# Attention block with mixture of experts on one core: rank products moved to the logits' step, rotary multiply ahead of the output multiply, small products behind the values, row bias added in the attention stage

**Trace summary.** The page is one execution under the profiler, slowest core; times in us unless marked ns, Lnnn a source line. Parts: engine busy times, 40 slices in busy tenths (PEclk is TensorE's granted clock), DMA queues, the critical chain, the costliest instruction groups (busy, mean ns, idle before and its releaser), DMA issues. The chain is left out here.

```text
span 1236.4 us, 38713 instructions
## 1 busy us (share of the span) xinstructions
PE 965.5 (78%) x14451; PEld 715.5 (58%) x14466; DVE 784.4 (63%) x2693; ACT 609.8 (49%) x1963; POOL 494.6 (40%) x484
## 2 busy tenths in 40 slices
PE   3669899898898988889887159999887778666752
PEld 3436666666666666666666048888655455445542
DVE  5477778777787777778775327776554436434644
ACT  4547677777777777677675023333342213212300
POOL 2346267373764827557332400000077777300000
PEclk8689999999999999999999569999996767677765
DMA  8536011020211201112000364444211212100000
GB/s 227 178 102 179 10 65 66 34 74 27 74 56 44 74 25 65 55 49 72 21 19 17 88 214 134 130 137 134 84 53 52 58 54 56 39 8 8 11 12 19
DMA packets 97560, 87.30 MB, mean 71 GB/s; under 512 B 14944, under 2 KB 79072, under 8 KB 97376
## 3 DMA queue, kind: packets, MB, share of 16 engines
q1 hardware_dynamic: 82896, 59.66, 15.5%
q0 software_dynamic: 9296, 20.99, 5.6%
q10 hardware_dynamic: 5184, 4.19, 1.1%
HBM read 34.45 MB, written 29.36 MB: 52 GB/s over the span
## 5 line engine op out<-in xcount | busy, mean ns | idle before, releaser
L807 ACT ACTIVATE prob<-prob,negmx 128x257 f32<-128x257 f32 (+1 forms) x512 | 242.3, 477 | 33.3 <-DVE negmx L706 31.3
L706 DVE CUSTOM_DVE_ANT_0 prob<-ps,window,nsink 128x256 f32<-128x256 f32 (+1 forms) x512 | 196.4, 441 | 0.9 <-PE ps L606 0.9
L896 POOL DMA_INDIRECT slots_x<-h,slot x128 | 125.9, 983 | 176.3 <-DVE slot L753 151.7
L404 POOL TENSOR_TENSOR swapped<-swapped,rope_sin 128x512 f32<-128x512 f32 x80 | 104.4, 1307 | 120.1 <-DMA swapped<-raw 119.8
L1398 POOL DMA_INDIRECT weu<-slots_y,slot_y x64 | 64.3, 1004 | 207.4 <-issue 207.4
L606 PE MATMUL ps<-qk 64*128 64x256 f32 (+1 forms) x1024 | 132.9, 379 | 4.6 <-PEq L442 4.2
L673 PE MATMUL ps<-probT,v 128*64 128x256 f32 x896 | 124.9, 394 | 0.7 <-DVE yT L788 0.7
L788 DVE TENSOR_TENSOR yT<-ps,yT 128x256 f32<-128x256 f32 x128 | 54.4, 425 | 100.7 <-ACT yT L859 100.4
L374 PE MATMUL ps<-hTs,wqk 128*128 128x512 f32 x160 | 91.1, 658 | 30.8 <-DVE qk L412 23.2
L606 PEld LDWEIGHTS ps<-qk 64*128 64x128 f32 x1024 | 84.0, 189 | 31.6 <-issue 19.0
L1125 PE MATMUL ps<-vn,At 32*32 32x8 f32 x4096 | 51.0, 198 | 60.4 <-issue 59.3
(11 more groups left out here) (217 smaller groups left out, 1960.6 us busy)
## 6 DMA issues: line engine op xcount, KB each, us to landing
swapped<-raw SPq DMA_DIRECT2D x160, 128.0 KB, 2.0
xblk<-slots_x SPq DMA_DIRECT2D x160, 64.0 KB, 1.9
slots_y<-yblk SPq DMA_DIRECT2D x40, 256.0 KB, 2.2
weu<-in_W_up SPq DMA_DIRECT2D x8, 512.0 KB, 4.3
acc<-in_x SPq DMA_DIRECT2D x4, 512.0 KB, 7.7
xT_kept<-xT SPq DMA_DIRECT2D x4, 512.0 KB, 3.6
slots_x<-zero POOLq DMA_DIRECT2D x4, 512.0 KB, 6.4
x_biased<-xb SPq DMA_DIRECT2D x4, 512.0 KB, 3.6
```

Source lines behind the costliest of these rows:

```text
L404: nc.gpsimd.tensor_tensor(m.swapped[:, r % RING, :], m.swapped[:, r % RING, :], m.rope_sin[:], ALU.mult).then_inc(s["sin_ready"], 1)
L706: nc.vector.tensor_tensor_reduce(out=m.prob[:, u % 4, j, 1 + w0:1 + W], in0=S[u % 2][:, j, w0:W], in1=m.window[:, w0:W], scale=-(float(DH) ...
L807: nc.scalar.activation(m.prob[:, u % 4, j, w0:W + 1], m.prob[:, u % 4, j, 1 + w0:W + 2], ACT.Exp, bias=m.negmx[:, u % 2, j:j + 1], scale=-1.0,
L896: pool.indirect_dma_start(a["slots_x"][:, :], slots, m.h2[:, sent, :], None).then_inc(m.rows_sent, 16)
```

**Timings so far.**

- median of 3 runs: 1235.91 us (1232.9 to 1243.65)
- profiled execution: 1238.44 us, span 1236.4 us
- TensorE busy: 965.5 us, 78% of the span
- VectorE busy: 784.4 us, 63%
- ScalarE busy: 609.8 us, 49%
- GpSimd busy: 494.6 us, 40%
- mean granted TensorE clock: 0.881

**Computes.**

```python
xn = _layernorm(x, axis=-1)
x = x + _L0_attn_ref(xn, ...) + _L0_ffn_ref(xn, ...)
...
def _L0_ffn_ref(x, ...):          # H=16 heads, KV=4, DH=64, E=32 experts, TOPK=4, window 128
    h = _rmsnorm(x, attn_norm_w)
    qkv = h @ qkv_w + qkv_b
    ...
    q = _apply_rope(q, sin, cos)
    k = _apply_rope(k, sin, cos)
    ...
    attn = jnp.exp(logits - denom_log)          # windowed, causal, with a sink per head
    y = jnp.einsum('bhqk,bhkd->bhqd', attn, v)
    x = x + (y @ proj_w + proj_b)
    h2 = _rmsnorm(x, ffn_norm_w).reshape(Bx * Tx, Dx)
    glogits = h2 @ gate_w + gate_b
    topv, topi = jax.lax.top_k(glogits, TOPK)
    ...
    return x + y2.reshape(Bx, Tx, Dx)           # y2: the chosen experts, weighted
```

**Patch.** The normalised rows go to memory without the bias, straight from their tile, and GpSimd adds the bias in attention, one row at a time, instead of in `start`. The factor `gt_own` in `gates_and_first` is made by ScalarE in four parts instead of by VectorE in one, and two exponentials there move to the end. In attention the counts move two steps earlier, into the step in which the next tile's logits are made; VectorE runs the rotary multiply ahead of the multiply of yT; and in steps without a preparation the small products stand behind the values.

```diff
 # start
@@ sync
+                sp.wait_ge(s["xn_ready"], NB * (b + 1))
+                sp.dma_start(a["xn"][:, ...], m.xs[:, b % 2, :, :]...).then_inc(s[f"xn_out_{b % 2}"], 16)
                 sp.wait_ge(s["xT_ready"], b + 1)
                 sp.dma_start(a["xT"][...], m.xT2[:, b % 2, :]).then_inc(...)
-                sp.wait_ge(s["biased"], b + 1)
-                sp.dma_start(a["x_biased"][...], m.xb[:, b % 2, :, :]...).then_inc(s["biased_out"], 16)
@@ gpsimd
-            pool.wait_ge(m.weights_loaded, 16 * len(list(weight_loads(m, a))))
+            pool.wait_ge(s["zeroed"], 1)
             for b in range(TURNS):
-                pool.wait_ge(s["xn_ready"], NB * (b + 1))
-                if b >= 2:
-                    pool.wait_ge(s["biased_out"], 16 * b)
-                nc.gpsimd.tensor_tensor(m.xb[...], m.xs[...], bc(m.projb[:, None, :], [P, NB, D]), ALU.add).then_inc(s["biased"], 1)
...
+                pool.wait_ge(s["xn_ready"], NB * b + 1)
                 pool.dma_start(a["slots_x"][...], bc(m.zero[:, None, :], [P, rest, D])).then_inc(m.slots_cleared, 16)
@@ vector, centred(b)
-                    dve.wait_ge(s["biased"], b - 1)
+                    dve.wait_ge(s[f"xn_out_{b % 2}"], 16 * (b // 2))
 # gates_and_first
@@ vector
-                nc.vector.tensor_tensor(m.gt_own[:], bc(m.gt[:]...), bc(m.chunk[...]), ALU.mult).then_inc(s["own_ready"], 1)
@@ scalar
+                    act.activation(m.gt_own[:, :, c, :], m.gt[:]..., ACT.Copy, scale=m.chunk[:, c:c + 1]).then_inc(s["own_ready"], 1)
 # attention
     def counts(st):
-        q, k = divmod(st - 14, 4)
+        q, k = divmod(st - 12, 4)
@@ tensor, small_products (the counts in columns E to 3E, beside the logits)
-                            pe.matmul(m.ps[:, PT_A, 0:E], m.before_bf[:], ...)
-                            pe.matmul(m.ps[:, PT_A, E:2 * E], m.ones_bf[:], ...)
+                            pe.matmul(m.ps[:, PT_A, E:2 * E], m.before_bf[:], ...)
+                            pe.matmul(m.ps[:, PT_A, 2 * E:3 * E], m.ones_bf[:], ...)
@@ tensor, step
                         if prep_step(st) is not None:
                             prepare(prep_step(st))
-                        small_products(st)
+                            small_products(st)
                         if 1 <= st <= U:
                             values(st - 1)
+                        if prep_step(st) is None:
+                            small_products(st)
@@ vector, step (behind the masks)
-                        if counted is not None:
-                            count(counted)
                         if k == 3:
                             ... logit ...
+                        if counted is not None:
+                            count(counted)
+                        if prep_step(st) is not None:
+                            prepare_cos(...)
                         if 1 <= st <= U:
                             ... yT ...
-                        if prep_step(st) is not None:
-                            prepare_cos(...)
@@ gpsimd
+                    def add_bias(r):
+                        pool.wait_ge(s[f"rows_{r % 2}"], 16 * (r // 2 + 1))
+                        nc.gpsimd.tensor_tensor(m.xb[:, r % 2, :, :], m.xb[:, r % 2, :, :], bc(m.projb[:, None, :], [P, TB, D]), ALU.add).then_inc(s["biased"], 1)
+                    add_bias(0)
                     for st in range(END + 4):
+                        if st % UR == UR - 1 and st // UR + 1 < ROWS:
+                            add_bias(st // UR + 1)
...
-                        sent, choice = divmod(st - 15, 4)
+                        sent, choice = divmod(st - 13, 4)
```

More of the change, by code:

```diff
@@ L141, in start @@
     names = ("loaded_0 loaded_1 loaded_2 loaded_3 loaded_ident loaded_wgt zeroed filled stats_ready aggr_ready ln_ready d_ready r1_ready r2_ready xn_ready h_ready "
-             "biased xn_T h_T xT_ready hT_ready z_done xT_out_0 xT_out_1 biased_out folded")
+             "xn_T h_T xT_ready hT_ready z_done xT_out_0 xT_out_1 xn_out_0 xn_out_1 folded")
     with semaphores(nc, m, names) as s, nc.Block() as block:
@@ L158, in _ @@
             for b in range(TURNS):
+                sp.wait_ge(s["xn_ready"], NB * (b + 1))
+                sp.dma_start(a["xn"][:, b * NB * D:(b + 1) * NB * D], m.xs[:, b % 2, :, :].rearrange("p t d -> p (t d)")).then_inc(s[f"xn_out_{b % 2}"], 16)
                 sp.wait_ge(s["xT_ready"], b + 1)
                 sp.dma_start(a["xT"][:, b * NB * P:(b + 1) * NB * P], m.xT2[:, b % 2, :]).then_inc(s[f"xT_out_{b % 2}"], 16)
-                sp.wait_ge(s["biased"], b + 1)
-                sp.dma_start(a["x_biased"][:, b * NB * D:(b + 1) * NB * D], m.xb[:, b % 2, :, :].rearrange("p t d -> p (t d)")).then_inc(s["biased_out"], 16)
             for n in range(2):
                 sp.wait_ge(s[f"xT_out_{n}"], 16 * TURNS // 2)
-            sp.wait_ge(s["biased_out"], 16 * TURNS)
+                sp.wait_ge(s[f"xn_out_{n}"], 16 * TURNS // 2)
         @block.gpsimd
@@ L170, in _ @@
             rest = (NBLK - SPARE) // TURNS
-            pool.wait_ge(m.weights_loaded, 16 * len(list(weight_loads(m, a))))
+            pool.wait_ge(s["zeroed"], 1)
             for b in range(TURNS):
-                pool.wait_ge(s["xn_ready"], NB * (b + 1))
-                if b >= 2:
-                    pool.wait_ge(s["biased_out"], 16 * b)
-                nc.gpsimd.tensor_tensor(m.xb[:, b % 2, :, :], m.xs[:, b % 2, :, :], bc(m.projb[:, None, :], [P, NB, D]), ALU.add).then_inc(s["biased"], 1)
-                if b == 0:
-                    pool.wait_ge(s["zeroed"], 1)
+                pool.wait_ge(s["xn_ready"], NB * b + 1)
                 pool.dma_start(a["slots_x"][E * REGION + (SPARE + b * rest) * P:E * REGION + (SPARE + (b + 1) * rest) * P, :].rearrange("(r p) n -> p r n", p=P),
@@ L457, in _ @@
                 nc.vector.tensor_scalar(m.gt[:], a1, 1.0 / 16.0, None, ALU.mult).then_inc(s["g_ready"], 1)
[L458 to L463, removed]
+                for k in range(5):
                     first(k)
@@ L467, in _ @@
                                         bc(m.tile_of_8[:, None, :, None], [P, TB, P // HR, NC]), ALU.mult).then_inc(s["tot_ready"], 1)
-                for k in range(7, NP + 1):
+                for k in range(5, NP + 1):
                     first(k)
@@ L485, in _ @@
                 mm.then_inc(s["sum_done"], 1)
-                for k in range(3, 6):
+                for k in range(3, 9):
                     products(k)
-                pe.wait_ge(s["own_ready"], 1)
+                pe.wait_ge(s["own_ready"], NC)
                 for b in range(B):
@@ L493, in _ @@
                 mm.then_inc(s["in_done"], 1)
-                for k in range(6, 9):
-                    products(k)
+                products(9)
                 pe.wait_ge(s["tot_ready"], 1)
                 pe.matmul(m.ps[:, 3, 0:NT * NC], m.head_rows[:], m.tot_own[:].rearrange("p q t c -> p (q t c)"), start=True, stop=True).then_inc(s["tot_done"], 1)
-                for k in range(9, NP):
+                for k in range(10, NP):
                     products(k)
@@ L511, in _, with own @@
                 act.activation(a3, a2, ACT.Ln, bias=1.0).then_inc(s["l_ready"], 1)
-                for k in range(4):
-                    raw(k)
+                def own(c):
+                    act.activation(m.gt_own[:, :, c, :], m.gt[:].rearrange("p (a h) -> p a h", h=NC), ACT.Copy, scale=m.chunk[:, c:c + 1]).then_inc(s["own_ready"], 1)
+                raw(0)
+                raw(1)
+                raw(2)
                 act.wait_ge(s["rem_done"], 1)
                 act.activation(m.e_out[:], m.ps[:, 0, :], ACT.Exp).then_inc(s["exps"], 1)
-                for k in range(4, 7):
+                act.wait_ge(s["g_ready"], 1)
+                for c in range(NC):
+                    own(c)
+                    raw(3 + c)
+                for k in range(3 + NC, NP):
                     raw(k)
@@ L519, in _ @@
                 act.activation(m.e_in[:].rearrange("p b n -> p (b n)"), m.ps[:, 2, :], ACT.Exp).then_inc(s["exps"], 1)
-                for k in range(7, 10):
-                    raw(k)
                 act.wait_ge(s["tot_done"], 1)
                 act.activation(m.decay[:], m.ps[:, 3, 0:NT * NC], ACT.Exp).then_inc(s["exps"], 1)
-                for k in range(10, NP):
-                    raw(k)
                 act.wait_ge(s["exps"], 3)
@@ L551, in attention @@
              "proj_done x2_ready x2_sq ms_ready r3_ready x2T_done x2Ts_ready gate_done gate_ready kept "
-             "top_ready idx_ready hot_ready chosen_ready rank_done slots_ready carry_ready picked_ready slot_ready biased_0 biased_1")
+             "top_ready idx_ready hot_ready chosen_ready rank_done slots_ready carry_ready picked_ready slot_ready rows_0 rows_1 biased")
     PT_A, PT_B, YP, PREP_BANK = 4, 5, 6, 7
@@ L646, in small_products @@
                             pe.wait_ge(s["chosen_ready"], counted + 1)
```

(30 more changed lines are left out.)

**Outcome.** New time over old: 0.9491, so faster.

The changed kernel takes 1173.72 us (median; 1173.13 to 1176.25) beside 1236.16 us for the kernel before: a ratio of 0.9491, 95% interval 0.9445 to 0.9536, or 62 us less. The profiled span went from 1236.4 to 1171.3 us, 65.0 us less.

The account below looks back on a forecast made before the run. TensorE was taken to set the pace in attention; 46 us of its waits there and 8 us in the first stage come off 1235.9 us, about 1182 us, range 1158 to 1212.

Parts of the forecast that it names:

- TensorE as the pace: Attention: TensorE, 88 to 99% busy in most slices, sets the pace; only removing its waits shortens the span, together 46 us.
- the rival: Attention, from the follow-up experiments: VectorE sets the pace, so putting the small products first costs under 5 us; no chance given.
- The rotary multiply: Attention: TensorE waits 21.1 us in 46 steps for it; run ahead of yT's multiply, it takes back 17 us.
- The counts: Attention: transposes wait 9.1 us for carry; counts in the step of the logits come sooner, gaining 7 us.
- The small products: Attention, 44 steps without preparation: they wait 33.0 us for ScalarE to empty their bank; values run meanwhile, gaining 22 us.
- a part returns: Attention: x2Ts and x2 get their inputs one set of value products later, so 22 of 33.0 us is gained.
- The strongest way to the other side: Attention: late x2 and x2Ts cost 33 us, VectorE beside GpSimd 20 us: 1248 us; slower by over 1% 0.03.
- The first stage: Start of the kernel: without GpSimd's add, multiplies run some 5 us shorter and the last store trails no add; 8 us.
- The gates stage: The stage of the gates, where gt_own is made: no change in time, left at 0.

**Why the prediction held in sum, and where its terms were off.**

Some names: yT is a unit's output, which ScalarE copies and VectorE then scales; x2 is a tile after the projection and x2Ts its transposed copy; carry holds the running totals of the experts' slots, which the counts update.

**The main cause.** TensorE paces attention, and it lost waits. The largest part is VectorE's new order: the rotary multiply, the last reader of the one PSUM bank of the preparation, used to stand behind the multiply of yT, for which VectorE waited on ScalarE. It is worth 26 to 34 of the 62 us. With only that order put back in the changed kernel the time was 1209.74 us instead of 1173.72 us; with only that order put into the kernel before it was 1209.0 us instead of 1234.68 us. The second part, 17 to 24 us, is the small products behind the value products in steps without a preparation: put back, 1199.57 us; alone in the kernel before, 1215.32 us.

**TensorE as the pace.** The prediction said that only TensorE's waits shorten the span. TensorE's idle time from the first to the last copy of hTs in attention fell from 49.6 to 14.9 us, 34.6 of the 37.3 us that this stretch lost, while TensorE, VectorE and ScalarE had the same work. The prediction read TensorE's slices there as 88 to 99% busy; the page's tenths say only 80% and more, and over this stretch it was 395.10 of 444.65 us, 89%. That VectorE sets the pace was the rival; with the small products put back first, and VectorE's order left as changed, 22 us came back, which the rival had at under 5. Nor is the gain VectorE's own wait: with the rotary multiply first in the kernel before, VectorE waited 44.2 us less for yT and the time fell by 25 to 26 us.

**The rotary multiply: 17 us forecast, 26 us measured alone, 34 us when taken out again.** The mechanism was right, VectorE does the multiply while it would have waited for yT; the size was off. The prediction took a discount from the wait's 21.1 us, which were read in a window that began 18 us after attention did and left out the two value parts of each row; over the whole stage it was 26.1 us with those, and 7.1 us in the changed kernel. And the gain grew with the other parts: in the 84 steps with a preparation the order was worth 25.3 us in the kernel before (404.3 to 379.0), 30.9 us with the small products behind the values (407.9 to 377.0) and 34.2 us with the counts moved too (405.7 to 371.5); of these only the middle pair differs in the first and the gates stage as well. With the order put back in the changed kernel TensorE's wait for VectorE's read of the bank was 39.0 us and no longer 26.1: what the other parts had taken from other waits went into this one.

**The counts: 7 us forecast for the wait for carry, 3 us measured by the ratio and 5 us in attention's stretch of the traces.** That wait did vanish from the chain of products, but the gain hung on the order above, and part of it was given back. With the small products behind the values, moving the counts took 2.2 us from the 84 steps with a preparation while the rotary multiply was last (407.9 to 405.7, in two kernels that differ in the first and the gates stage too), and 5.5 us once it was first (377.0 to 371.5). In the 43 steps without a preparation the counts cost 3.6 us (162.1 to 165.7), and at the stage's end, where they finish two steps earlier, they saved 3.0 us (29.8 to 26.8). With the counts put back the kernel took 1179.57 us, and the intervals of the two ratios overlap.

**The small products: 22 us forecast, 17 to 20 us measured alone, 22 to 24 us when taken out again.** Alone it is 16.5 us in attention's stretch of the traces and 20 us by the ratio of the times; taken out again, 24.4 and 22 us. The 33.0 us of waits fell to 2.9 us. The forecast that a part returns also held: in the changed kernel those steps are 16.0 us shorter, 181.7 to 165.7, and the value products wait 13.4 us for yT, where they had waited 0.7 us. The strongest way to the other side in the prediction was that x2 and x2Ts, delivered later, hold up VectorE and ScalarE in order; it is there, at a part of the forecast size. The 1248 us given for that side were also too high by its own terms: with the small products' gain cancelled and 20 us added, the rotary multiply's 17 us, the counts' 7 us and the first stage's 8 us leave 1224 us. One such step of the changed kernel's timeline:

```profile
552.07 0.33 PE L650 MATMUL ps<-ident,x 128*128 128x128 f32 x1
...
552.43 0.27 ACT L847 COPY x2Ts<-ps 128x128 f32<-128x128 f32 x1 [1.17 <-PE ps L650]
...
553.38 0.35 ACT L855 COPY yT<-ps 128x256 f32<-128x256 f32 x1
...
553.76 0.42 DVE L786 TENSOR_TENSOR yT<-ps,yT 128x256 f32<-128x256 f32 x1 [1.55 <-ACT yT L855]
...
554.34 1.08 PE L667 MATMUL ps<-probT,v 128*64 128x256 f32 x8 [1.05 <-DVE yT L786]
```

ScalarE waits 1.17 us for the transpose that now stands behind the values, its copy of yT comes after that, then VectorE's multiply, and the next value products stand for 1.05 us.

**The first stage: 8 us forecast, 8.2 us measured in the pair of traces, 5.6 to 8.2 us over all.** The multiplies of the last two turns ran 5.27 and 4.32 us beside GpSimd's adds and now take 2.19 us each, 5.2 us less in all, as forecast, and the last store is issued at 36.33 us instead of 44.17 us. The next stage began at 41.1 to 42.6 us in the five traces with the new first stage, and at 48.2 to 49.3 us in the three with the old. The pair behind the 8.2 us is the widest of these, and the mean granted clock in this stage was 0.77 before and 0.97 after. The two traces with the new stage at 0.73 and 0.74 gave 42.4 and 42.6 us, so the gain does not hang on the clock, but about 1 us of it may. No run puts the bias back alone. The wait of 3.58 us ahead of the multiplies was not removed: it is 4.42 us, now for the store of the rows.

**The gates stage: 0 forecast, 3 to 5 us measured.** This term was missed. VectorE's 2.28 us for gt_own stood among its work on the parts of row 0, and TensorE waited 5.57 us for them; with the old code put back in the changed kernel it waited 5.3 us again. ScalarE, busy for 14.1 of the 28.3 us of the new stage, had the time. The stage took 33.0 to 33.2 us in four traces with the old code and 28.3 to 30.1 us in four with the new one. In the whole time of one run that is not visible, because the unchanged part from the routing weights on took between 529.0 and 536.4 us in the profiled executions.

**The sum.** In the traces 8.2 + 4.6 + 52.3 - 0.1 = 65.0 us against 8 + 0 + 46 = 54 us forecast: the time of 1173.72 us is 8 us under the forecast of 1182 us, inside the range. The rotary multiply and the gates gave more than forecast, the counts less. That the sum came so near is in part luck: it adds the parts as if each were worth the same with and without the others, and the runs show that they are not.

The Trainium skill ("Perfetto Trace Analysis", Optimization Strategy) says to find the gaps on the engine that is being optimised, to look for the instruction whose semaphore ends them, and to make that one start sooner. That is what paid here, and the traces put a number on it: 26 us for the order of two VectorE operations that are each no shorter than before.

**What to carry to other kernels.**

Where an engine with spare time both releases a buffer to the busiest engine and waits for something itself, put the release ahead of the wait: the order of two operations in one step was worth 26 us of 1235, and neither got faster. Products that need a shared bank belong behind work whose inputs are already there, as long as no engine further on meets their results in its own order ahead of something more urgent. A list of waits isn't a list of separate gains: with the small products behind the values and the rotary multiply still last, moving the counts took away a wait of 17.8 us for carry, and the wait for the preparation's bank grew from 26.1 to 39.0 us.

**What the runs showed of the hardware that was not expected.**

VectorE beside GpSimd. Eight multiplies of 128x128 took 5.27 us while GpSimd's add of 2.37 us ran, and 2.19 us in the changed kernel with no GpSimd arithmetic there. That they would get shorter was forecast; that single operations in attention show the same was not: the making of `hot` (128x128, two inputs) took 1.17 us when it began 0.26 us behind GpSimd's multiply of 1.27 us, and 0.29 us when GpSimd did nothing.

```profile
163.74 1.27 POOL L399 TENSOR_TENSOR swapped<-swapped,rope_sin 128x512 f32<-128x512 f32 x1
164.00 1.17 DVE L726 TENSOR_TENSOR hot<-idx,iota_e 128x128 f32<-128x128 uint32 x1
...
576.54 0.29 DVE L726 TENSOR_TENSOR hot<-idx,iota_e 128x128 f32<-128x128 uint32 x1
```

VectorE's operation ended 0.16 us behind GpSimd's. The Trainium skill ("SBUF — State Buffer", SBUF: two separate sides) says that the two engines share one pair of ports, which one of them holds for a whole instruction while the other is blocked. These rows agree, in that VectorE's operation lasted until GpSimd's had ended. Another row is less plain: a `hot` that is recorded as starting 0.25 us ahead of GpSimd's multiply, at 303.54 us, took 1.69 us and also ended 0.17 us behind it. No run here takes GpSimd's multiply away from this stage, so what it costs attention in all stays open.
